# Attention's value mix on four 64x64 tiles, and the transposed input moved to the values' bank

**Trace summary.** The page is one execution under the profiler, slowest core; times in us unless marked ns, Lnnn a source line. Parts: engine busy times, 40 slices in busy tenths (PEclk is TensorE's granted clock), DMA queues, the critical chain, the costliest instruction groups (busy, mean ns, idle before and its releaser), DMA issues. The chain is left out here.

```text
span 370.4 us, 9656 instructions; the slowest of 8 cores (368.9 to 370.4 us)
## 1 busy us (share of the span) xinstructions
PE 349.1 (94%) x3430; PEld 314.3 (85%) x3430; DVE 266.5 (72%) x687; ACT 216.6 (58%) x462; POOL 190.2 (51%) x350
## 2 busy tenths in 40 slices
PE   6999999999999999999999999999998999999940
PEld 4887799898988999999999999999897898989720
DVE  2549788998997977888876795665466584537666
ACT  4655767666665374655566757665565545453545
POOL 7045636547677362444455567677452543333451
PEclk9899999999999999999999999999999999999975
DMA  7890523301202113113131311433122000000112
GB/s 192 192 288 7 117 69 88 116 7 47 70 9 68 28 30 103 26 45 91 27 82 27 91 29 32 107 98 95 22 79 61 18 2 14 16 16 2 59 44 85
DMA packets 21120, 24.07 MB, mean 65 GB/s; under 512 B 11344, under 2 KB 18000, under 8 KB 21072
## 3 DMA queue, kind: packets, MB, share of 16 engines
q1 hardware_dynamic: 21072, 23.44, 23.6%
HBM read 18.62 MB, written 1.57 MB: 55 GB/s over the span
## 5 line engine op out<-in xcount | busy, mean ns | idle before, releaser
L547 PE MATMUL bank<-w_hi,xt_hi 128*128 128x384 f32 x240 | 87.2, 363 | 1.4 <-DVE w_lo L1263 1.3
L547 PE MATMUL bank<-xt_hi,w_hi 128*128 128x256 f32 x288 | 82.9, 288 | 0.5 <-ACT m_kept L1127 0.5
L547 PE MATMUL bank<-w_hi,xt_lo 128*128 128x384 f32 x240 | 81.3, 339 | 0.0
L547 PE MATMUL bank<-w_lo,xt_hi 128*128 128x384 f32 x240 | 81.2, 338 | 0.0
L547 PE MATMUL bank<-xt_lo,w_hi 128*128 128x256 f32 x288 | 80.0, 278 | 0.0
L547 PE MATMUL bank<-xt_hi,w_lo 128*128 128x256 f32 x288 | 79.9, 277 | 0.0
L547 PEld LDWEIGHTS bank<-xt_hi,w_hi 128*128 128x128 f32 x288 | 54.1, 188 | 4.8 <-issue 4.4
L1846 POOL TENSOR_TENSOR attn_work<-attn_work,vec 128x384 f32<-128x384 f32 x32 | 33.1, 1054 | 42.5 <-ACT attn_work L973 42.5
L547 PEld LDWEIGHTS bank<-xt_hi,w_lo 128*128 128x128 f32 x288 | 54.3, 189 | 0.0
L547 PEld LDWEIGHTS bank<-xt_lo,w_hi 128*128 128x128 f32 x288 | 54.2, 188 | 0.0
L547 PEld LDWEIGHTS bank<-w_hi,xt_hi 128*128 128x128 f32 x240 | 45.6, 190 | 5.7 <-issue 1.5
(11 more groups left out here) (173 smaller groups left out, 731.6 us busy)
## 6 DMA issues: line engine op xcount, KB each, us to landing
w_raw<-in_weights SPq DMA_DIRECT2D x18, 576.0 KB, 4.3
v_in<-v_kept_tile SPq DMA_DIRECT2D x64, 49.5 KB, 2.0
vec<-in_vectors SPq DMA_DIRECT2D x6, 288.0 KB, 4.6
normed<-in_x SPq DMA_DIRECT2D x8, 192.0 KB, 6.1
edges<-in_adj SPq DMA_DIRECT2D x48, 32.0 KB, 1.8
out<-normed SPq DMA_DIRECT2D x8, 192.0 KB, 1.9
vec<-in_vectors SPq DMA_DIRECT2D x2, 480.0 KB, 6.5
vec<-in_vectors SPq DMA_DIRECT2D x4, 192.0 KB, 4.8
```

The costliest lines, as they stand in the source:

```text
L547: last = nc.tensor.matmul(outp, l(c), r(c), start=(c == 0 and k == 0), stop=(c == C - 1 and k == 2))
```

**Old kernel.**

| | before |
|---|---|
| time, median of 3 runs | 371.62 us (371.48 to 372.82) |
| profiled execution | 372.15 us, span of the slowest core 370.4 us |
| spans of the 8 cores | 368.9 to 370.4 us |
| TensorE busy (loads apart) | 349.1 us, 94% |
| VectorE, ScalarE, GpSimd busy | 72%, 58%, 51% |
| mix products (L764), 384 instructions | 14.7 us busy, mean 224 ns |
| score products (L747), 384 instructions | 14.2 us busy, mean 278 ns |

**Task.**

```python
def _L1_gnn_ref(x, spatial_encoding, edge_encoding, Wq, Wk, Wv, bv, Wo, bo):
    ...
    scores = jnp.einsum('bqhd,bkhd->bhqk', q, k) * scale + bias
    row_nonzero = jnp.any(scores != 0, axis=-1, keepdims=True)
    scores = jnp.where(row_nonzero, scores, -jnp.inf)
    p = jax.nn.softmax(scores, axis=-1)
    p = jnp.nan_to_num(p)
    out = jnp.einsum('bhqk,bkhd->bqhd', p, v).reshape(b, n, h)
    return out @ Wo.T + bo

def _L2_gnn_ref(input_graph, adj, Wq, bq, Wk, bk, Wv, bv, beta):
    ...
    scores = jnp.where(adj_e > 0, scores, jnp.asarray(-9000000000000000.0, scores.dtype))
    probs = jax.nn.softmax(scores, axis=-1)
    out = jnp.einsum('bhqk,bkhd->bqhd', probs, v)
    return out.transpose(0, 2, 1, 3).reshape(input_graph.shape[0], input_graph.shape[1], D)
...
    x = _layernorm(x + _L0_gnn_ref(x, adj, ...), axis=-1)
    x = _layernorm(x + _L1_gnn_ref(x, adj, adj, ...), axis=-1)
    x = _layernorm(x + _L2_gnn_ref(x, adj, ...), axis=-1)
    x = _layernorm(x + _L3_gnn_ref(x, adj, ...), axis=-1)
```

**Patch.** The probabilities of each head (64 rows) now meet only that head's values: 24 products of 64 rows x 33 columns an item in place of 12 of 128 rows x 66. The even heads write bank 6 and the odd ones bank 7 (`MIX_BANKS`), and the zero half of `v_in` is gone. Values and projection move to bank 2, where attention's transposed inputs go too (from the sixth input, `beside_values`); they wait for one another through `v_kept` and `xt_lo_ready`, the projection among them. In the second attention layer the input's transposes no longer come ahead of the scores but behind the mix, as in the first. `divide` reads two banks.

```diff
--- before.py
+++ after.py
@@ -146,7 +146,7 @@
         values = flat_work[:, 0:6 * D].rearrange("p (b x) -> p b x", b=2)
         ctx_sum = flat_work[:, 6 * D:8 * D].rearrange("p (b d) -> p b d", b=2)
         v_kept_tile = sb("v_kept_tile", [P, 2, 2, SUPERS, VS])
-        v_in = sb("v_in", [P, 2, 2, 2, SUPERS, VS])
+        v_in = sb("v_in", [P, 2, 2, SUPERS, VS])
         addend = sb("addend", [P, 2, N])
         add_a = sb("add_a", [P, 2, N])
         add_b = sb("add_b", [P, 2, N])
@@ -175,12 +175,13 @@
         U_AT, TURNED_AT = 0, 2 * P
         Y_BANK = EARLY_T_BANK = 4
 
-        MIX_BANK, V_BANK = 2, 6
+        MIX_BANKS, V_BANK = (6, 7), 2
 
         TWO_AT = (3 * 512, 4 * 512 + 2 * P)
         T_BANK = 7
         ht_ps = bank[:, T_BANK, 0:D]
-        mixed = bank[:, MIX_BANK, 0:HEADS * VS].rearrange("p (h x) -> p h x", h=HEADS)
+        mixed = bank[:, MIX_BANKS[0]:MIX_BANKS[1] + 1, 0:SUPERS * VS].rearrange(
+            "p r (s x) -> p s r x", s=SUPERS)
 
         class Count:
 
@@ -340,7 +341,11 @@
 
         def turned(n):
 
-            return bank[:, EARLY_T_BANK if RUN <= n < RUN + EARLY else T_BANK, 0:D]
+            return bank[:, EARLY_T_BANK if RUN <= n < RUN + EARLY else V_BANK if beside_values(n) else T_BANK, 0:D]
+
+        def beside_values(n):
+
+            return RUN + 5 <= n < RUN + 5 + RUN
 
         def turned_before(n):
 
@@ -479,7 +484,7 @@
                     sp.wait_ge(*mixed_ready.upto(n - 2))
                 for g in range(2):
                     for r in range(2):
-                        sp.dma_start(v_in[halves[r], b, g, r].rearrange("p s x -> p (s x)"),
+                        sp.dma_start(v_in[halves[r], b, g].rearrange("p s x -> p (s x)"),
                                      v_kept_tile[halves[g], b, r].rearrange("p s x -> p (s x)")
                                      ).then_inc(v_spread.sems[b], 16)
 
@@ -573,8 +578,10 @@
                     pe.wait_ge(*fin_ready.upto(n - PAIRS))
                 if n > 0 and turned_before(n) is not None:
                     pe.wait_ge(*xt_lo_ready.upto(turned_before(n)))
-                if ht_lo_ready.has(n - 6):
-                    pe.wait_ge(*ht_lo_ready.upto(n - 6))
+                if beside_values(n) and v_kept.has(n - 3):
+                    pe.wait_ge(*v_kept.upto(n - 3))
+                if n == RUN + 5 + RUN:
+                    pe.wait_ge(*heads_ready.upto(2 * RUN - 1))
                 if n == RUN:
                     pe.wait_ge(*z_ready.upto(n - 6))
                 for c in range(C):
@@ -593,6 +600,8 @@
                     pe.wait_ge(*read.upto(n - 1))
                 elif v_kept.has(n - 1):
                     pe.wait_ge(*v_kept.upto(n - 1))
+                if heads_ready.has(n - 2):
+                    pe.wait_ge(*heads_ready.upto(n - 2))
                 mat, source = m if n // PAIRS in DIGCN else 2, (xt_hi[:, n % 4], xt_lo[:, n % 4])
                 token_major(bank[:, bk, 0:D], n, mat, *source).then_inc(value_ready[m].sem, 1)
 
@@ -722,7 +731,9 @@
                         last.then_inc(probs_t_ready[k].sem, 1)
 
                 def attention_value(n):
-                    pe.wait_ge(*xt_lo_ready.upto(n))
+                    pe.wait_ge(*xt_lo_ready.upto(n + 2 if beside_values(n + 2) else n))
+                    if n == RUN:
+                        pe.wait_ge(*own_kept.upto(RUN - 1))
                     if n % PAIRS == 0:
                         weights_split(n // PAIRS, 2)
                     if v_kept.has(n - 1):
@@ -758,24 +769,31 @@
                         pe.wait_ge(*probs_t_kept[k].upto(n))
                     if heads_ready.has(n - 1):
                         pe.wait_ge(*heads_ready.upto(n - 1))
+                    if ht_lo_ready.has(n - 1):
+                        pe.wait_ge(*ht_lo_ready.upto(n - 1))
+                    elif n == RUN:
+                        pe.wait_ge(*xt_lo_ready.upto(RUN + 4))
+                    if n == 2 * RUN - 1:
+                        pe.wait_ge(*value_raw[0].upto(2 * RUN))
                     for u in range(SUPERS):
                         hp = 2 * (u % C) + u // C
-                        for g in range(2):
-                            last = nc.tensor.matmul(bank[halves[g], MIX_BANK, hp * 2 * VS:(hp + 1) * 2 * VS],
-                                                    probs_t[:, u, halves[g]], v_in[:, n % 2, g, :, hp],
-                                                    start=True, stop=True)
+                        for r in range(2):
+                            for g in range(2):
+                                last = nc.tensor.matmul(bank[halves[g], MIX_BANKS[r], hp * VS:(hp + 1) * VS],
+                                                        probs_t[halves[r], u, halves[g]],
+                                                        v_in[halves[r], n % 2, g, hp], start=True, stop=True)
                     last.then_inc(mixed_ready.sem, 1)
 
                 def project(n):
                     pe.wait_ge(*ht_lo_ready.upto(n))
                     weights_split(2, 3)
                     pe.wait_ge(*v_kept.upto(n + 3))
+                    pe.wait_ge(*xt_lo_ready.upto(n + 6))
                     token_major(bank[:, V_BANK, 0:D], n, 3, ht_hi[:, n % 2], ht_lo[:, n % 2]
                                 ).then_inc(proj_ready.sem, 1)
 
                 def transpose_heads(n):
                     pe.wait_ge(*heads_ready.upto(n))
-                    pe.wait_ge(*xt_lo_ready.upto(n + 5))
                     for c in range(C):
                         last = nc.tensor.transpose(ht_ps[:, c * P:(c + 1) * P], heads[:, c * P:(c + 1) * P],
                                                    ident[:, :])
@@ -786,17 +804,13 @@
                         transpose_probs(item(5))
                     if item(3) is not None:
                         attention_value(item(3))
-                    fill = item(6) is not None and item(6) // PAIRS == 3
-                    if fill:
-                        transpose_x(next_input(s, item))
                     if item(4) == 2 * RUN - 1:
                         features(2 * RUN, 1, (0,))
                     if item(4) is not None:
                         score(item(4))
                     if item(5) is not None:
                         mix(item(5))
-                    if not fill:
-                        transpose_x(next_input(s, item))
+                    transpose_x(next_input(s, item))
                     m, n = qk_batch_at(s, item)
                     if n is not None:
                         pe.wait_ge(*xt_lo_ready.upto(n + 1))
@@ -859,7 +873,7 @@
                         pe.wait_ge(*centred.upto(first - 1))
                     else:
                         pe.wait_ge(*probs_t_kept[1].upto(first - 1))
-                        pe.wait_ge(*heads_ready.upto(first - 1))
+                        pe.wait_ge(*xt_lo_ready.upto(2 * RUN + 4))
                     for g in range(2):
                         for j in range(2):
                             keys = halves[g if j else 1 - g]
@@ -1582,7 +1596,8 @@
                 def divide(n):
                     b = n % 2
                     dve.wait_ge(*mixed_ready.upto(n))
-                    nc.vector.reciprocal(hinv[:, b], mixed[:, :, HD]).then_inc(hinv_ready.sem, 1)
+                    nc.vector.reciprocal(hinv[:, b].rearrange("p (s r) -> p s r", r=2), mixed[:, :, :, HD]
+                                         ).then_inc(hinv_ready.sem, 1)
                     dve.wait_ge(*hinv_ready.upto(n))
                     factor = hinv
                     if n // PAIRS == 2:
@@ -1597,10 +1612,10 @@
                         dve.wait_ge(*ht_ready.upto(n - 1))
                     elif z_summed.has(n - 1):
                         dve.wait_ge(*z_summed.upto(n - 1))
-                    nc.vector.tensor_tensor(heads[:, :].rearrange("p (h d) -> p h d", h=HEADS),
-                                            mixed[:, :, 0:HD],
-                                            factor[:, b].unsqueeze(2).broadcast_to([P, HEADS, HD]),
-                                            ALU.mult).then_inc(heads_ready.sem, 1)
+                    nc.vector.tensor_tensor(
+                        heads[:, :].rearrange("p (s r d) -> p s r d", r=2, d=HD), mixed[:, :, :, 0:HD],
+                        factor[:, b].rearrange("p (s r) -> p s r", r=2).unsqueeze(3).broadcast_to([P, SUPERS, 2, HD]),
+                        ALU.mult).then_inc(heads_ready.sem, 1)
 
                 def body(s, item):
                     layer_begins(1, s - 3)
@@ -1787,7 +1802,6 @@
             step(nc.gpsimd.memset(plus_half[:, :], 0.5))
             step(nc.gpsimd.memset(eps[:, :], 1e-5))
             step(nc.gpsimd.memset(minus_one[:, :], -1.0))
-            step(nc.gpsimd.memset(v_in[:, :, :, :, :, :], 0.0))
             step(nc.gpsimd.memset(v_kept_tile[:, :, :, :, :], 1.0))
             nc.gpsimd.memset(biggest[:, :, :], 0.0).then_inc(v_tiles_set, 1)
             step(nc.gpsimd.memset(delta_t[:, :, :], 0.0))
```

**Estimate beforehand.** TensorE was taken to set the time. The second attention layer's -1.6 us, the first's +0.8 us and zero for new waits at transitions sum to -0.8 us: 370.8 us, range 368.3 to 376.0.

**Effect.** Slower: a run takes 1.0% more time than it did.

The changed kernel takes 376.47 us (median of 4, 376.05 to 376.63), the kernel before 372.22 us beside it: ratio 1.0103, 95% interval 1.0058 to 1.0148. It is slower by 4.2 us, where 370.8 us was forecast and the range ended at 376.0. In two of all the runs told of here the cores of one die had a lower granted clock and the time was 415 us; the ratios leave these slow runs out.

The account below looks back on a forecast made before the run.

Parts of the forecast that it names:

- The mix gains 0.20 us a step: TensorE's mix: 0.15 us to fill and drain and 48 pairs of 11 ns, 0.65 us in place of 0.85 a step.
- The first attention layer loses 0.1 us a step: Output projection waits for VectorE's low part of the transposed input; shorter mix gains nothing there; +0.8 us in all.
- The second attention layer gains the whole 1.6 us, and moving the input's transposes behind the mix costs nothing: Eight steps gain 0.2 us each from the mix; the moved transposes are free, their reader coming a step later.
- The new waits where the stages meet cost nothing: At the stages' transitions, the new waits were put at zero.
- The strongest way to the other side: Every mix pair costs 24 ns: mix 1.15 us, 16 x 0.3 = 4.8 us more, kernel 376.4 us; no chance of its own.

**Why the prediction was wrong.**

The main cause of the 4.2 us: the new bank plan makes TensorE wait for two readers of PSUM that it had not waited for. The output projection now waits for VectorE, in seven steps, and the last mix waits for ScalarE, after which the clock fell on most cores. With the projection alone in another bank the kernel took 373.34 us instead of 376.47, with the first linear product of the relational stage alone in another bank 374.05, with both 371.19, against 372.22 before the change. With the old mix on the new banks it took 375.98: the loss is there with either mix.

Point by point:

- **The mix gains 0.20 us a step.** The size was right by luck: scores and mix together went from 1.67 to 1.49 us a step, 0.18 less. The forecast put all of it into the mix's own products, 0.15 us and 48 pairs of 11 ns, which add up to 0.68 us and not to its 0.65. The mix's own slot (from its start to the next group's) only fell from 0.85 to 0.79 us. The other 0.12 us came from the handover, as scores and mix now both use 64x64 tiles: the scores' slot is 0.82 us ahead of a 128x64 mix and 0.70 ahead of a 64x64 one, and with the old mix on the new banks it is 0.81 again. The Trainium skill, "TensorEngine Tiling (Array Packing)", Key Properties, says that changing the tiling mode drains TensorE. The traces agree, and 0.12 us is what it cost here.
- **The first attention layer loses 0.1 us a step.** The wait was foreseen, its size was not: a step went from 9.37 to 9.62 us, 0.25 more, 1.7 us over seven steps where 0.8 was put down for eight. The forecast compared the end of VectorE's low part with the start of the projection, found them 0.04 us apart, and added little for the handover. The loop that sets the step (0.98 us from the start of the scores to VectorE's first work on them, 4.19 of VectorE's work, then projection 1.66, heads' transposes 0.33, probabilities' transposes 0.58, values 1.74) comes to 9.48, and 0.14 us from VectorE's end to the first product makes 9.62. The projection itself became 0.07 us longer, from 1.59 to 1.66, once it started behind a wait. That the mix isn't in the loop was right, and the old mix on the new banks shows it: again 9.61 us.
- **The second attention layer gains the whole 1.6 us, and moving the input's transposes behind the mix costs nothing.** Wrong: from the last transpose of the heads to the last transposes of the probabilities it gained 0.3 us (54.7 to 54.8 against 55.0 to 55.1). In the kernel before, the input's transposes (0.42 us) filled the time in which ScalarE copies the transposed probabilities out of the banks that the scores then write. That copy ends 2.44 us behind the start of the probabilities' transposes in both kernels, and the scores now come sooner and wait for it, up to 0.3 us in three steps of five. In the same way TensorE now idles 0.4 us before the relational stage's first products, where those transposes had stood. The forecast asked only who reads the moved work, not what it had hidden. This is read from the traces; no run moved the transposes alone.
- **The new waits where the stages meet cost nothing.** Wrong, put at zero without a reason, and the furthest off. The mix now shares a bank with the relational stage's linear product, so the last mix waits until ScalarE has emptied it: 2.55 us between the starts of the last probabilities' transposes and of the mix, where the kernel before had 1.65. Behind this one wait the granted clock falls from 1.00 to 0.50, the lower level, for some 3.4 us on 5 of 8 cores, and from the last mix to the last relational product those cores need 1.6 us more on average (92.2 to 92.5 against 90.7 to 90.9). The time is that of the slowest core, and one core with the fall is enough to set it. With the linear product elsewhere the mix started 0.9 us sooner, the clock stayed at 1.00 on all 8 cores, and that edit alone gave back 2.4 us although the linear product then waited 0.4 us for its new bank. In the profiled execution of each kernel the clock fell on 5, 3 and 2 of 8 cores in the three kernels with the long wait, and on none in the three without it. The clock's part is thus a consequence of the wait in these runs; why it spares some cores isn't settled. A further 0.5 us lies between the last mix and the first relational product (1.31 us against 0.85), as the input's transposes now stand there.
- **The strongest way to the other side**, a floor of 24 ns for every pair of load and product, put the time at 376.4 us. That is close to what was measured, by luck: the 48 pairs started (0.85-0.22)/47 = 0.013 us apart on average, and with both waits gone the kernel was not slower than before (0.9978, 0.9955 to 1.0001).

The sum from the traces, on a core where the clock falls: first steps -0.4, first attention layer +1.7, second one up to the last transposes of the probabilities -0.3, the last mix's longer wait +0.9, from there to the first relational product +0.5, the clock +1.6: 4.0 of the 4.2 us.

**What to carry to other kernels.**

A bank plan is priced by its waits, not by its products: for each bank that gets a second user, write down who empties it last, when, and which loop of engines this closes; a slack that was gone by 0.04 us became 0.25 us a step here. Look also at the one-off places, where stages meet: here one wait of 1.7 us on a busy TensorE was followed by a lower clock that cost another 1.6 us. Before moving work that seems free to move, ask what it had been covering.

**What the hardware showed that was not expected.**

- Products of 33 columns on four 64x64 tiles, with their loads, started every 13 ns on average (48 pairs, 0.85 us from the first start to the last end at 0.22 us each); those of 66 columns on two 128x64 tiles every 30 ns ((0.92-0.22)/23). So a limit on how fast pairs are issued had not set the latter.
- From the end of VectorE's instruction in the profile to the first product that waited for it lay 0.14 us, and the product group behind the wait was 0.07 us longer.
- An idle stretch of TensorE of 1.7 us, where it had been busy 27.3 of the 28 us from 230 to 258 us, was followed by half the clock on 5 of 8 cores, and on 3 and 2 of 8 in two edited kernels that kept the wait. One of 0.8 us, in the two kernels with the linear product in another bank, was followed by it on none of 8, and one of 0.5 us (the kernel before) on none of 8.
